# Layer 0's scans all write to SBUF; VectorE multiplies with C in place there, one unit later

### Which function is being tuned?

```python
dA = jnp.exp(d[..., None] * A)                       # d: delta, per channel; A: per channel and state
h = dA * h + (d * u)[..., None] * b[:, :, None, :]   # 16 states per channel
y = jnp.sum(h * c[:, :, None, :], axis=-1)           # product with C, summed over states
```

### What was edited?

All 16 units now scan into `HC`. The product with C of the 14 units that VectorE multiplies is done in place in `HC`, after the scan of the next unit, by the new function `times_c` of VectorE; it waits for the end column of its unit to be saved. `keep_end` reads `HC` for all units and waits for the scan alone. TensorE's `delta` waits for the scan of two units before, where it waited for that unit's saved end.

```diff
                 def delta(k, n, j):
                     q, r = group(n)
-                    pe.wait_ge(hl_up, j + NDIR * NG - 1)
+                    pe.wait_ge(scanned, j - 1 + BRING)
...
                 def keep_end(k, n, s):
...
-                    if n in POOLED:
-                        act.wait_ge(scanned, s * NG + n + 1 + BRING)
-                        h = HC[n % HCRING]
-                    else:
-                        act.wait_ge(hc_up, by_dve(s, n) + 2)
-                        h = da(n % 2)
+                    act.wait_ge(scanned, s * NG + n + 1 + BRING)
+                    h = HC[n % HCRING]
                     nc.scalar.copy(HL[:, k * NG + g:k * NG + g + 1], h[:, end:end + 1]).then_inc(hl_up, 1)
...
+                def times_c(k, n, j):
+                    dve.wait_ge(scanned, j + 1 + BRING)
+                    dve.wait_ge(hl_up, j + 1 + NDIR * NG)
+                    nc.vector.tensor_tensor(HC[n % HCRING], HC[n % HCRING], CB[k % 2], ALU.mult).then_inc(hc_up, 1)
...
-                        to = HC[n % HCRING] if n in POOLED else h
-                        nc.vector.tensor_tensor_scan(to[:, ::turn], h[:, ::turn], DBU[n % BRING][:, ::turn],
+                        nc.vector.tensor_tensor_scan(HC[n % HCRING][:, ::turn], h[:, ::turn], DBU[n % BRING][:, ::turn],
                                                      HL[:, k * NG + g:k * NG + g + 1],
                                                      ALU.mult, ALU.add).then_inc(scanned, 1)
-                        if n in POOLED:
-                            continue
-                        dve.wait_ge(scanned, j + 1 + BRING)
-                        nc.vector.tensor_tensor(HC[n % HCRING], h, CB[k % 2], ALU.mult).then_inc(hc_up, 1)
+                        if n and n - 1 not in POOLED:
+                            times_c(k, n - 1, j - 1)
+                        if n == 0 and not first:
+                            times_c(k - 1, NG - 1, j - 1)
 
                 each_step(step)
+                times_c(NDIR - 1, NG - 1, (b + 1) * UNITS - 1)
```

### What did one profiled run look like?

How to read it: one execution, slowest core, us unless ns; L and a number is a source line. 1 busy time by engine, 2 the same in 40 slices (tenths; PEclk the granted TensorE clock), 3 DMA queues, 4 the chain that set the end, 5 groups by cost and what they waited for, 6 DMA issues and landing times. The chain is left out here.

```text
span 6764.0 us, 67310 instructions
## 1 busy us (share of the span) xinstructions
PE 4847.8 (72%) x17476; PEld 1922.5 (28%) x17540; DVE 5203.2 (77%) x4716; ACT 3587.5 (53%) x6165; POOL 4108.7 (61%) x2187
## 2 busy tenths in 40 slices
PE   6666656666656666666566665877779889989987
PEld 2221112221112221112121111435444443344435
DVE  7999996999996999997899997454556552289952
ACT  5665656666656666665666664455541136522252
POOL 5988873888982988983798993231005530067720
PEclk8887778887878888888888787888889999999998
DMA  5777763777772777772777774000000000000006
GB/s 159 183 178 179 180 159 106 182 182 181 183 179 92 187 176 181 181 176 86 197 182 179 182 179 144 4 0 8 0 7 1 0 10 0 0 1 0 0 3 250
DMA packets 218590, 757.10 MB, mean 112 GB/s; under 512 B 32640, under 2 KB 33024, under 8 KB 211072
## 3 DMA queue, kind: packets, MB, share of 16 engines
q1 hardware_dynamic: 217984, 753.19, 43.1%
q10 hardware_dynamic: 256, 0.07, 0.0%
HBM read 633.46 MB, written 67.11 MB: 104 GB/s over the span
## 5 line engine op out<-in xcount | busy, mean ns | idle before, releaser
L931 POOL TENSOR_TENSOR l_R<-l_R 128x1024 f32<-128x1024 f32 x1024 | 2391.0, 2354 | 332.4 <-DMA l_R<-l_du 296.2
L1041 DVE TENSOR_TENSOR_SCAN l_PS<-l_PS,l_HL,l_R 128x1024 f32<-128x1024 f32 x896 | 2107.5, 2352 | 192.8 <-ACT l_PS L747 117.3
L396 PE MATMUL l_PS<-l_S,l_SEL 96*128 96x512 bf16 x2048 | 757.2, 459 | 1383.8 <-ACT l_HL L760 1237.3
L747 ACT ACTIVATE l_PS<-l_PS,l_A 128x512 f32<-128x512 f32 x2048 | 1266.8, 657 | 881.3 <-PE l_PS L396 881.3
L1047 DVE TENSOR_TENSOR l_R<-l_PS,l_R 128x1024 f32<-128x1024 f32 x896 | 1097.5, 1225 | 31.0
L396 PEld LDWEIGHTS l_PS<-l_S,l_SEL 96*128 96x128 bf16 x2048 | 137.9, 103 | 2173.0 <-ACT l_HL L760 1907.4
L426 PE MATMUL l_PS<-l_R,l_W 128*32 128x512 f32 x4096 | 611.8, 724 | 19.8 <-DVE l_R L1047 19.8
L367 PE MATMUL l_PS<-l_R,l_W 128*128 128x512 f32 x1024 | 582.8, 698 | 12.3 <-ACT l_MID L735 9.6
L2104 POOL TENSOR_TENSOR l3a_H<-l3a_SQ 128x512 f32<-128x512 f32 x128 | 276.2, 2158 | 459.2 <-DVE l3a_SQ L2204 459.2
L1791 POOL TENSOR_TENSOR l2f_H<-l2f_PR 128x512 f32<-128x512 f32 x128 | 161.7, 1264 | 581.4 <-DVE l2f_PR L1874 575.6
L760 ACT COPY l_HL<-l_PS 128x1 f32<-128x1 f32 x896 | 144.3, 161 | 461.6 <-DVE l_R L1047 459.6
(11 more groups left out here) (356 smaller groups left out, 8453.6 us busy)
## 6 DMA issues: line engine op xcount, KB each, us to landing
l_R<-l_du SPq DMA_DIRECT2D x1024, 512.0 KB, 6.4
l_du<-l_R SPq DMA_DIRECT2D x64, 512.0 KB, 2.9
l_R<-l_u SPq DMA_DIRECT2D x56, 512.0 KB, 9.8
l3f_XN<-w SPq DMA_DIRECT2D x26, 1024.0 KB, 14.3
l_R<-xT SPq DMA_DIRECT2D x8, 2048.0 KB, 7.8
l_u<-l_R SPq DMA_DIRECT2D x32, 512.0 KB, 4.9
l_S<-l_HI SPq DMA_DIRECT2D x256, 64.0 KB, 2.3
l_S<-l_MID SPq DMA_DIRECT2D x256, 64.0 KB, 5.4
```

The costliest lines, as they stand in the source:

```text
L396: nc.tensor.matmul(PS[:, 2 * (n % 2) + h, :], SEL[0:96, r * P:(r + 1) * P], S[:, k % 2, q, h * CH:(h + 1) * CH], start=True, stop=True).th ...
L747: ins = nc.scalar.activation(bank, bank, ACT.Exp, scale=A[:, k * NG + g:k * NG + g + 1])
L931: nc.gpsimd.tensor_tensor(DBU[n % BRING], DUB[n % DRING], BB[k % 2], ALU.mult).then_inc(dbu_up, 1)
L1041: nc.vector.tensor_tensor_scan(to[:, ::turn], h[:, ::turn], DBU[n % BRING][:, ::turn], HL[:, k * NG + g:k * NG + g + 1], ALU.mult, ALU.add ...
```

### What were the times without the change?

| | before |
|---|---|
| median of 3 runs | 6773.99 us (6765.21 to 6788.72) |
| profiled execution | 6765.78 us, span 6764.0 us |
| VectorE (DVE) busy | 5203.2 us, 77% |
| TensorE (PE) busy | 4847.8 us, 72% |
| GpSimd (POOL) busy | 4108.7 us, 61% |
| ScalarE (ACT) busy | 3587.5 us, 53% |

### What happened to the run time?

Slower: a run takes 7.6% more time than it did.

| | before | after |
|---|---|---|
| median | 6776.34 us (6765.21 to 6788.72) | 7293.55 us (7289.97 to 7297.42) |
| ratio, 95% interval | | 1.0763 (1.0743 to 1.0783) |
| profiled execution | 6765.78 us, span 6764.0 | 7297.42 us, span 7295.6 |
| GpSimd busy | 4108.7 us, 61% | 4998.4 us, 69% |
| VectorE busy | 5203.2 us, 77% | 5409.0 us, 74% |

The kernel became 7.6% slower. The costliest groups of the page after answer to the earlier trace rows: line, engine, operation, shapes, count; busy us, mean ns of one; idle before it and what ended it.

The account below looks back on a forecast made before the run. GpSimd was taken to bound layer 0's step: 51.7 us of work plus 14 to 16 us standing still plus about 1 us of waits, 68 us; 10 us more over 64 steps is 640 us, so 7415 us, range 7270 to 7620.

Parts of the forecast that it names:

- The main cause: Layer 0: VectorE's product with C reads both operands from SBUF, making GpSimd stand still about 1 us; slower, chance 0.93.
- Exclusion for a whole instruction: VectorE's product of two SBUF tiles and a GpSimd instruction exclude each other; layer 3's sum took 2.18 against 1.26 us.
- GpSimd becomes the bound: Layer 0: GpSimd, at 66 to 68 us a step with the standing still, replaces VectorE's 54.8 us as bound.
- The size of the step: Layer 0: one step of 16 units goes from 58.0 to 68 us, 10 us more, 640 us over 64 steps.
- standing still: Layer 0: GpSimd held up by 14 VectorE products a step, 1.0 to 1.15 us each, 14 to 16 us.
- The own waits for ScalarE and DMA: Layer 0: GpSimd's waits for ScalarE and DMA stay after the change, about 1 us a step.
- The start: Layer 0: the step before the change, from unit 2's scan to that of the next step, taken as 58.0 us.
- The gain of the new order: Layer 0: VectorE no longer waits for its own scan before each product, worth at most 3 us a step.
- if nothing collided: Layer 0: the product slips into GpSimd's gaps, giving 2 us a step back, 6645 us; chance of faster 0.05.
- GpSimd's 6 us of slack: Layer 0 before the change: VectorE bounds the step, and GpSimd, with 51.7 us of work, is 6 us behind.
- the 3 us a step that the forecast held ready for VectorE's waits: Layer 0: if VectorE also waits behind GpSimd's products and they mesh badly, up to 3 us a step more.

### Why was the prediction right, with one step too large?

The forecast was 7415 us (7270 to 7620) and slower with a chance of 0.93; 7293.55 us was measured.

**The main cause, as forecast.** The kernel became slower because the change makes VectorE's product with C read both its operands from SBUF, where one came from PSUM, and such a product and a GpSimd product that reads SBUF do not run at the same time. With the operand alone changed and the old order kept (and the larger of the two numbers taken in place of the product, which takes no longer by itself), the kernel took 7518.75 us against 6780.93; with the new order kept and the operand read from PSUM (the product with h left out), it took 6665.52 us. So the operand costs 738 us in the old order and 7293.55 - 6665.52 = 628 us in the new one, and the order by itself, with the operand in PSUM, gives 115 us back. The slowdown of 517 us is the operand's 628 less the order's 115, up to 4 us between two medians of the kernel before.

**Exclusion for a whole instruction: right.** The forecast read it from layer 3, where a GpSimd sum of 1.26 us takes 2.18 beside such a product. The trace after shows it on both engines: a GpSimd product started together with one of VectorE takes 3.41 in place of 2.35 us, and a VectorE product started in the middle of one of GpSimd takes 2.18 in place of 1.19 us. The Trainium skill, page "SBUF — State Buffer", section "Who interferes with whom", says that a VectorE instruction with two SBUF inputs and a GpSimd instruction that reads SBUF use one read interface, and that the later one is held until the first is through; both kinds of wait in this trace agree. One thing differs: with recorded starts 0.02 us apart it was VectorE, the later one in the record, that went first.

**GpSimd becomes the bound: right.** The forecast had GpSimd's work and its waits add up to more than VectorE's, so that GpSimd sets the pace. It was 350.89 of 400 us busy in a stretch of layer 0 and is 398.72 of 400 after. With its two products with C per step moved to VectorE, the changed kernel fell to 7150.07 us, 2.2 us a step, although VectorE had more to do.

**The size of the step: too large.** The forecast had 51.7 us of GpSimd's own work, 14 to 16 us of standing still and 1 us of its own waits, took 68 us, and set that against 58.0. Measured: GpSimd's busy time grew from 4108.7 to 4998.4 us, 13.9 us in each of 64 steps, and it idles 0.2 us a step (1.28 us in 400). 51.7 + 13.9 is 65.6, and the trace has a step of 65.56 us. The time standing still is the lower end of what was forecast, 1.0 us for each of the 14 products where the forecast allowed 1.0 to 1.15. That VectorE waits too takes nothing off it, as GpSimd paid for nearly every product. In the trace after, 893 of its instructions of 128x1024 in layer 0 took over 2.45 us, 1.0 us too long in the mean, beside 896 products of VectorE; in the trace before it was 16. VectorE's wait (its products average 1546 ns, 0.35 us over the 1197 that they take with the operand from PSUM) comes on top. The own waits for ScalarE and DMA nearly vanished; that the slower step gives those more time is likely, and was not tested. The start was too large as well: 58.0 us was a single, long step, and the next one in the same trace took 57.4. Over a whole image the mean step went from 57.0 to 65.0 us, so the start was taken 1.0 us too long and the end 3.0 us. The growth is 8.1 us (517 / 64) against the forecast's 10: together 1.9 us a step, 121 us.

**The gain of the new order: right in size.** The forecast gave VectorE's shorter chain 3 us a step at most, and 6645 us if nothing collided. With the operand from PSUM it is 1.8 us a step and 6665.52 us. The forecast left it out of its sum, since there GpSimd sets the step. The order did matter with the operand in SBUF too, in another way.

**What the forecast did not see.** How much VectorE waits, and so which engine sets the pace, depends on the order. GpSimd pays about the same in both: its busy time grew by 12.6 us a step in the old order and by 13.9 in the new one. In the old order a product follows at once on its scan and ScalarE, TensorE and the next scan wait on it, so VectorE's own wait for GpSimd goes almost whole into the step: 0.96 us for each of 14 products is 13.5 us, the step grew by 11.5, and the kernel took 7518.75 us. With such an operand in only 7 of 14 units the old order took 7096.69 us, 43% of that cost; GpSimd's 6 us of slack did not shield it, as the waits that counted were VectorE's. In the new order VectorE waits 0.35 us a product and has slack for it (348.59 of 400 us busy), so the 3 us a step that the forecast held ready for VectorE's waits was not needed. Why the new order is worth 225 us with the operand in SBUF (7518.75 to 7293.55) and 115 us with it in PSUM is argued from this and was not tested by itself.

### What carries over to other kernels?

Before an operand of VectorE is moved from PSUM to SBUF, look at what GpSimd does in the same stretch: with both operands in SBUF, two busy engines become one queue for these instructions, and a step takes at least the sum of GpSimd's time and VectorE's products, here 51.7 + 14 x 1.0 = 65.7 us, and not the larger of the two. In the new order the step came out at that sum. In the old one it is only the floor: there VectorE's waits made it 68.5 us (57.0 before and 11.5 more), and with 7 such products 61.9 where the sum is 58.7. Here the way to the shorter order without that price would need the scanned values in PSUM until the product is done; no such kernel was built. Look for the same instruction with two lengths in one trace (1.26 and 2.2 us here); it prices such a collision before any change is made.

### What did the runs show of the hardware?

- A wait for the other engine is counted as busy time of the one that waits. With the operand alone changed VectorE showed 391.86 and GpSimd 373.11 of 400 us busy, while they ran one at a time for part of it; only the mean durations (2188 against 1225 ns) tell.
- Neither engine was starved. In the changed kernel GpSimd ran products back to back, and VectorE's product never took more than 3.40 us, its own 1.19 and one GpSimd product of 2.2; the longest GpSimd product with B was 3.45 us, its own 2.35 and one of VectorE of 1.1. Whoever waits gets its turn at the end of the other's current instruction.
- Which one waits can't be read from the recorded starts when these are close. With GpSimd recorded 0.02 us earlier VectorE went ahead (1.19 us against 3.41); with GpSimd 0.14 us earlier GpSimd did (2.35 us against VectorE's 3.29).
- Where the product's first operand came from PSUM, no collision showed in either direction: in the kernel before, all 896 of VectorE's products took 1224 to 1226 ns, beside GpSimd's products of 2354 ns in the mean. The scans, with one input from PSUM and one from SBUF, took 2336 to 2352 ns in the mean in every kernel.
